# Row maxima of a second attention: one transpose for four, a join on one input, and an earlier place in the queue

**Profile.** How to read it: one execution, slowest core, us unless ns; L and a number is a source line. 1 busy time by engine, 2 the same in 40 slices (tenths; PEclk the granted TensorE clock), 3 DMA queues, 4 the chain that set the end, 5 groups by cost and what they waited for, 6 DMA issues and landing times. The chain is left out here.

```text
span 1590.7 us, 22409 instructions
## 1 busy us (share of the span) xinstructions
PE 1490.5 (94%) x8030; PEld 981.2 (62%) x8030; DVE 1022.9 (64%) x2013; ACT 821.9 (52%) x1487; POOL 292.1 (18%) x276
## 2 busy tenths in 40 slices
PE   6866999999999999999979999898999999999998
PEld 4645777676667777768868888786553333333355
DVE  5754666666666666655643433463788998899646
ACT  5324666666666666652222121223317777787854
POOL 2762111111121111100000000003310244342221
PEclk9987999999999999999979999999999999999999
DMA  4142122122121221126212110106630444430001
GB/s 140 54 183 86 57 93 68 66 69 66 64 70 64 71 99 45 31 87 197 100 53 77 62 60 20 53 5 169 185 54 5 68 82 81 82 67 15 17 12 53
DMA packets 63170, 116.57 MB, mean 73 GB/s; under 512 B 12830, under 2 KB 32414, under 8 KB 61774
## 3 DMA queue, kind: packets, MB, share of 16 engines
q1 hardware_dynamic: 62708, 114.23, 24.5%
q10 hardware_dynamic: 288, 0.79, 0.3%
q0 software_dynamic: 64, 0.11, 0.0%
HBM read 82.78 MB, written 29.66 MB: 71 GB/s over the span
## 5 line engine op out<-in xcount | busy, mean ns | idle before, releaser
L2019 DVE TENSOR_REDUCE ah_minus_half<-ah_ring 128x1 f32<-128x512 f32 x512 | 321.9, 680 | 59.8 <-PE ah_ring L1925 58.4
L995 DVE CUSTOM_DVE_ANT_0 mh_score<-mh_score,mh_mask 128x128 f32<-128x128 f32 (+7 forms) x256 | 195.9, 765 | 181.1 <-PE mh_score L806 181.0
L1989 ACT ACTIVATE ah_probs<-ah_score 128x1024 f32<-128x1024 f32 x256 | 248.6, 1023 | 69.7 <-PE ah_score L1942 69.0
L916 ACT ACTIVATE mh_probs<-mh_score,mh_minus_max 128x128 f32<-128x128 f32 (+7 forms) x256 | 189.8, 741 | 40.0 <-DVE mh_minus_max L995 35.9
L1925 PE MATMUL ah_ring<-ah_k_stack,ah_q_stack 48*128 48x512 f32 x512 | 178.5, 463 | 13.0 <-DMA ah_k_stack<-qk_scratch 4.3
L1925 PEld LDWEIGHTS ah_ring<-ah_k_stack,ah_q_stack 48*128 48x128 f32 x512 | 78.9, 187 | 172.8 <-DVE ah_minus_half L2019 160.0
L1070 POOL TENSOR_TENSOR h_lo<-mh_pe,h_hi 64x512 fp32r<-64x512 f32 x64 | 81.9, 1279 | 458.9 <-ACT h_hi L902 455.3
L1942 PE MATMUL ah_score<-ah_q_stack,ah_k_stack 49*128 49x512 f32 x512 | 155.3, 443 | 6.0 <-DMA ah_q_stack<-ah_rows 4.3
L804 PE MATMUL mh_score<-shared,h_hi 128*128 128x512 f32 (+3 forms) x384 | 151.9, 396 | 2.9 <-ACT mh_probs L916 2.9
L1957 PE MATMUL ah_mix<-ah_probs,ah_v 128*32 128x512 f32 x1024 | 139.7, 618 | 0.6 <-ACT ah_probs L1989 0.6
L806 PE MATMUL mh_score<-shared,h_lo 128*128 128x512 f32 (+3 forms) x384 | 132.9, 346 | 0.0
(11 more groups left out here) (238 smaller groups left out, 2895.9 us busy)
## 6 DMA issues: line engine op xcount, KB each, us to landing
mh_w<-in_w_pairs SPq DMA_DIRECT2D x16, 896.0 KB, 5.5
x<-in_w_inner SPq DMA_DIRECT2D x14, 768.0 KB, 4.1
pe_scratch<-fr_pe_out SPq DMA_DIRECT2D x4, 2048.0 KB, 6.6
mh_pe<-pe_scratch SPq DMA_DIRECT2D x16, 512.0 KB, 3.9
mh_spread<-inverse_scratch SPq DMA_DIRECT2D x64, 128.0 KB, 2.8
a_scratch<-mh_mixed SPq DMA_DIRECT2D x32, 256.0 KB, 2.4
x<-a_scratch SPq DMA_DIRECT2D x8, 1024.0 KB, 6.3
qk_scratch<-ai_ring SPq DMA_DIRECT2D x32, 256.0 KB, 2.6
```

The source lines that it names most:

```text
L916: nc.scalar.activation(probs[:, s % 2, 0:width], score_ps[s % 2][:, base:base + width], ACT.Exp, bias=minus_max[:, s % 4:s % 4 + 1], scale ...
L995: nc.vector.tensor_tensor_reduce(out=scores, in0=scores, in1=mask[:, S - width:S], scale=-1.0, scalar=3e38, op0=ALU.add, op1=ALU.min, accu ...
L1989: nc.scalar.activation(probs[:, 2 * (u % 2) + c, :], score_ps[c][:].rearrange("p e n -> p (e n)"), ACT.Exp, scale=MHA_SCALE).then_inc(prob ...
L2019: nc.vector.reduce_max(minus_half[:, m:m + 1], ring[:, m % 3, :], AX.X, negate=True).then_inc(max_taken, 1)
```

**Starting point.**

| what | value |
|---|---|
| time, median of 3 executions (lowest to highest) | 1592.31 us (1588.86 to 1597.08) |
| the profiled execution's own time, its span | 1592.52 us, 1590.7 us |
| granted TensorE clock, mean of the span | 0.97 |
| busy over the span: TensorE, VectorE, ScalarE | 1490.5, 1022.9, 821.9 us |
| reduction of one ring bank (line 2019) | 512 times, mean 680 ns |
| 1320 to 1360 us: TensorE, VectorE busy, granted clock | 37.63, 33.66 us, 0.96 |
| 1360 to 1400 us: the same | 37.71, 34.69 us, 0.96 |
| 1400 to 1440 us: the same | 39.09, 37.11 us, 1.00 |

**Task.**

```python
x = x + _layernorm(_L0_attn_ref(_layernorm(x), ...))      # first attention
x = x + _layernorm(_L0_ffn_ref(_layernorm(x), ...))
x = x + _layernorm(_L1_attn_ref(_layernorm(x), attn_qkvw, attn_qkvb, attn_ow, attn_ob))   # second attention
x = x + _layernorm(_L1_ffn_ref(_layernorm(x), qweight, scales, zeros, bias))

def _L1_attn_ref(x, attn_qkvw, attn_qkvb, attn_ow, attn_ob):   # B, S = 2, 256 for its own input; here 1, 1024
    qkv = (x @ attn_qkvw + attn_qkvb).reshape(B, S, 3, 32, 16)
    q, k, v = (jnp.transpose(qkv[:, :, i], (0, 2, 1, 3)) for i in range(3))
    probs = jax.nn.softmax(jnp.einsum('bhqd,bhkd->bhqk', q, k) / sqrt(16), axis=-1)
    ctx = jnp.einsum('bhqk,bhkd->bhqd', probs, v)
    return ctx.transpose(0, 2, 1, 3).reshape(B, S, 512) @ attn_ow + attn_ob
```

**Patch.** The join of the two key halves' maxima becomes one reduction by minimum over an axis of two, where it was an operation on two inputs, and it writes its 16 columns in another order (column pair, row half, tile). Four 32 by 32 transposes become one of 128 by 32, so `rows` is now 128 partitions of 32 numbers. The rows are sent with eight transfers of 8 pieces of 128 bytes where there were four of 4 pieces of 512 bytes. In the SyncE queue the rows of a group's second half come ahead of the sums of the group before and of the stack reload.

```diff
--- before.py
+++ after.py
@@ -1741,7 +1741,7 @@
         bias_f, bias_hi, bias_lo = (sb(n, [P, 2 * D // P]) for n in ("bias_f", "bias_hi_part", "bias_lo_part"))
         minus_half = sb("minus_half", [P, TOTAL])
         minus_max = [sb(f"minus_max{i}", [P, 32]) for i in range(NHALF)]
-        rows = [sb(f"rows{i}", [32, P]) for i in range(NHALF)]
+        rows = [sb(f"rows{i}", [P, 32]) for i in range(NHALF)]
 
         ring = ctx.enter_context(nc.psum_tensor("ah_ring", [P, 3, BANK], F32))
         score_ps = products.banks
@@ -1804,11 +1804,12 @@
 
             def put_max(g, half):
                 sp.wait_ge(rows_ready, NHALF * g + half + 1)
-                for head in range(4):
-                    p, c = divmod(head, 2)
-                    row = 64 * p + PARTS
-                    sp.dma_start(q_stack[g % DEPTH][row:row + 1, c, half * BANK:(half + 1) * BANK].bitcast(F32),
-                                 rows[half][4 * head:4 * head + 4, :]).then_inc(rows_in[half], 16)
+                for c in range(2):
+                    to = q_stack[g % DEPTH][PARTS:P:64, c, half * BANK:(half + 1) * BANK].bitcast(F32)
+                    by_quarter = to.rearrange("p (t k q) -> p t k q", t=4, k=4)
+                    for k in range(4):
+                        first = 32 * k + 8 * c
+                        sp.dma_start(by_quarter[:, :, k, :], rows[half][first:first + 8, :]).then_inc(rows_in[half], 16)
 
             def load_weights(k):
                 if k == 0:
@@ -1851,10 +1852,10 @@
             put_max(1, 0)
             shares.spread_inverse(sp, 0, 0)
             for g in range(1, GROUPS):
+                put_max(g, 1)
                 shares.put(sp, g - 1, 1, out, out_taken)
                 if DEPTH <= g + 2 < GROUPS:
                     reload_stacks(g + 2, range(2))
-                put_max(g, 1)
                 shares.spread_inverse(sp, g - 1, 1)
                 if g <= ND:
                     load_weights(g - 1)
@@ -1935,7 +1936,7 @@
                 if (g, u, c) == (0, 0, 0):
                     pe.wait_ge(products.v_ready, NT)
                 if j == 0 and c == 0:
-                    pe.wait_ge(rows_in[half], 16 * 4 * (g + 1))
+                    pe.wait_ge(rows_in[half], 16 * 8 * (g + 1))
                 wait(pe, probs_ready, 2 * (NUNIT * g + u) + c - 1)
                 for p in (first, 1 - first):
                     rows = stack_rows(p, PARTS + 1)
@@ -2024,18 +2025,14 @@
                     dve.wait_ge(cleared, NHALF)
                 dve.wait_ge(max_taken, HALF_MAX * (b + 1))
                 wait(dve, rows_ready, b - 1)
-                halves = minus_half[:, HALF_MAX * b:HALF_MAX * (b + 1)].rearrange("q (t c two p) -> q t c two p", c=2, two=2, p=2)
-                nc.vector.tensor_tensor(minus_max[half][:, 0:16].rearrange("q (p c t) -> q t c p", p=2, c=2),
-                                        halves[:, :, :, 0, :], halves[:, :, :, 1, :], ALU.min).then_inc(max_joined, 1)
+                halves = minus_half[:, HALF_MAX * b:HALF_MAX * (b + 1)].rearrange("q (t c two p) -> q t c p two", c=2, two=2, p=2)
+                nc.vector.tensor_reduce(minus_max[half][:, 0:16].rearrange("q (c p t) -> q t c p", p=2, c=2), halves, AX.X, ALU.min).then_inc(max_joined, 1)
 
             def turn(b):
                 half = b % NHALF
                 dve.wait_ge(max_joined, b + 1)
-                wait(dve, rows_in[half], 16 * 4 * (b // NHALF))
-                for k in range(4):
-                    quarter = slice(32 * k, 32 * k + 32)
-                    last = nc.vector.transpose(rows[half][:, quarter], minus_max[half][quarter, :])
-                last.then_inc(rows_ready, 1)
+                wait(dve, rows_in[half], 16 * 8 * (b // NHALF))
+                nc.vector.transpose(rows[half][:], minus_max[half][:]).then_inc(rows_ready, 1)
 
             for half in range(NHALF):
                 nc.vector.memset(minus_max[half][:], 0.0).then_inc(cleared, 1)
```

**Outcome.** Faster: a run takes 1.2% less time than it did.

| | before | after |
|---|---|---|
| time, median (lowest to highest) | 1592.53 us (1588.86 to 1597.08), 4 executions | 1574.16 us (1572.75 to 1576.97), 4 executions |
| ratio, 95% interval | | 0.9881 (0.984 to 0.9922), 18.9 us faster |
| the same, beside the experiments | 1591.60 us | 1577.28 us, ratio 0.9913 (0.9895 to 0.9932), 13.8 us |
| the same, a third time | 1590.40 us | 1574.12 us, ratio 0.9902 (0.9879 to 0.9924), 15.6 us |
| first exponential of the second attention starts | 1191.3 us | 1187.9 us |

The change makes the kernel 14 to 19 us faster, about 1%. The three comparisons agree within their intervals; their ratios leave out one slow execution of the kernel before (3501.68 us). In the pair of profiles 14.1 us of the 19.7 us lie between the first and the last exponential of the second attention, 3.4 us ahead of them and 2.2 us behind.

The account below looks back on a forecast made before the run. The prediction took TensorE and VectorE to bind each other through a ring of three score banks; -3 us (VectorE's saving), -7 us (stalls for rows) and +1 us (eight issues) gave -9 us, so 1583 us, range 1575 to 1592.

Parts of the forecast that it names:

- Late rows stall TensorE, worth 7 us: Second-half rows queued behind the stack reload: TensorE waits 4.3 us in four places, the clock falls; about 7 us comes back.
- VectorE's time, worth 3 us: Second attention: cheaper transposes and join save VectorE 0.7 us per half, 11 us in all, of which 3 us counts.
- The savings would add: Second attention: the separate terms were simply summed, -3 - 7 + 1 = -9 us.
- Eight issues, worth 1 us in the last half: SyncE queue: eight issues for four send rows 2.4 us later per half; only the last half feels it, 1 us.
- The join: VectorE's join of maxima, one per half: taken at 316 ns, with the one-input form put at about 0.2 us.

**Why the prediction failed: VectorE's saving counted nearly in full.**

The main cause of the 14 to 19 us is that VectorE's time counts nearly one for one once TensorE never waits for rows, and that the change makes both savings at once. With the new order alone the kernel took 1585.33 us against 1591.60, 5.9 us less by the ratio. With the cheaper transposes and join alone, in the old order and with eight transfers, it took 1592.31 us, no gain. With both it took 1577.28 us, 13.8 us less in the same job. The forecast was 1583 us, 9 us less, in a range of 1575 to 1592; 1574.16 us lies just outside it.

- **Late rows stall TensorE, worth 7 us: about right.** The forecast took 4.3 us of waits and the slow mixes behind them (a mix is the eight matmuls that weight the values; some took 1.82 us, others 0.99). Sent ahead of the reload the rows never keep TensorE waiting, and this gave 5.9 us (interval 3.2 to 8.6).
- **VectorE's time, worth 3 us: this is the term that failed.** The prediction had the saving right, 0.7 us per half (the profile shows 0.77 us before and 0.12 after, from the first transpose to the next maximum), but counted only a quarter of 11 us, since TensorE was busy 39.09 of 40 us and its matmuls waited for VectorE a mere 4.0 us. With the 0.65 us put back into the changed kernel as transposes that nobody reads it took 1581.22 us against 1574.12, 7.1 us more, where 0.65 us times the twelve halves inside the stage that have a maximum behind them are 7.8 us. About 2 of the 7.1 us can be the clock; but in a stretch of 250 us where both ran at the full clock, the padded kernel made 356 maxima and the changed one 365, which is 6.2 us of pace for 7.2 us put back. With four transposes set apart among the maxima, so without a burst of VectorE's work, and the new order, the kernel was 9.6 us slower than one with a single wide transpose and the same join, of which some 3 us can be the clock. So the cost needs no burst, though a burst may add to it. With the order changed and three of the four transposes left out, in the old layout (three quarters of the maxima are then left out), the kernel was 19.4 us faster than before. So once no wait for rows is in the way, VectorE's time counts nearly one for one.
- **How that could have been seen.** The list of waits gave 4.0 us to the matmuls of the ring, and 160.0 us in 260 places to their weight loads, both on VectorE. Much of the 160.0 us is not time lost, since matmuls ran meanwhile, and they fell only to 150.6 us; but they say how often TensorE's next step hung on VectorE. TensorE's busy share of 98% was read as TensorE at its limit, though the ends of matmuls are modelled in a profile. The count that settles it is that of the stage's own steps, both stretches at the full clock: 57 maxima in 40 us before and 60 after, with TensorE busy 39.09 and 39.22 us and VectorE 37.11 and 37.04.
- **The savings would add: wrong, and not asked.** With three transposes of four left out, in the old order and with four transfers, the gain was 2.7 us (from 6.7 us faster to 1.3 slower), and TensorE waited for rows 5.3 us. That fits a start of the second half that hangs on the queue (sums, twelve loads, rows), so that VectorE's saving is waited away; no run isolates this. It holds for the order too: between the two kernels with the cheap transposes and eight transfers it was worth 15.0 us by the medians, and 6.3 us beside the old transposes.
- **Eight issues, worth 1 us in the last half: wrong in place.** In the last half no wait for rows appeared. Behind the stack reload, where the prediction did not look because the order moves the rows away, eight transfers in place of four made the kernel before 6.2 us slower (7.8 us of waits instead of 4.3, with longer stretches at half clock). Less the 2.7 us above, that fits the zero of the cheaper transposes in the old order. In the new order eight transfers beside the old transposes gave 3.0 us instead of 5.9, a difference within the intervals.
- **The join: a small point that came out another way.** Its mean of 316 ns was read as its price. Its median was 182 ns, the one-input form takes 178, and going back to two inputs in the changed kernel cost nothing that could be measured (0.9883 against 0.9881, 0.9902 and 0.9913).

The other 3.4 us ahead of the stage and 2.2 us behind it, in the first pair of profiles, were not taken apart. Repeats of the comparison gave 13.8 and 15.6 us, so some of the 18.9 us may be spread between executions. One thing had no term in the prediction: with the new order, the two-input join and four transposes in a row, a join of about 1 us and the transposes behind it made TensorE wait 0.84 us, and in the profiles of both such kernels the clock fell behind it. In the kernel before such waits (0.83 us, twice) were followed by no fall, so what it is worth stays open.

**What to carry to other kernels.**

Where two engines hand a ring of banks to each other, judge which one sets the pace by the steps finished in equal stretches at the same clock, not by busy shares or by the waits of the matmuls. Many waits of the weight loads are a hint, and no more: they hardly fell here when the pace rose. When a stall and a slow engine lie in the same loop, ask what each saving is worth once the other is made, since a single-change test can show zero or little for a part that is worth 7 to 8 us in the whole. And a padding experiment should be checked in the timeline for the time it really adds: three wide transposes added 0.28 us where 0.65 were meant.

**What the runs showed of the hardware.**

- **Transposes of different quarters do not overlap.** Transposes of 32 by 32 that read four different quarters of the partitions started 0.21 us apart, and wide ones, which all start at partition 0, 0.10 us apart with 170 ns each; a wide one behind one of another quarter again needed the 0.21 us. The Trainium skill, page "VectorE: DVE Perf Modes", section "Two Vector instructions with no wait between them", says that an instruction whose input starts in another group of 32 partitions than the input of the last instruction that read the same memory starts only when all earlier ones have finished. The traces agree, also with a maximum out of PSUM in between: with the transposes spread, the first one, of the quarter where the join's input starts, began 0.60 us after the start of a maximum (1238.08 to 1238.68), before that maximum had ended, and the next one, of another quarter, 0.66 us after (1238.81 to 1239.47), behind its end at 1239.45. So setting such transposes apart did not make them cheaper: 0.74 us for four instead of 0.77.
- **A two-input join waits for GpSimd.** All four long joins of the kernel before (0.40 to 1.01 us) ended 0.03 to 0.05 us after a GpSimd operation on two tensors, as this one (start us, length us; GpSimd first, VectorE second):

```profile
1263.70 1.27 POOL L1553 TENSOR_TENSOR h_lo<-as_c,h_hi 64x512 fp32r<-64x512 f32 x1
```
```profile
1264.01 1.01 DVE L2028 TENSOR_TENSOR ah_minus_max<-ah_minus_half 128x16 f32<-128x16 f32 x1
```

The join ended 0.05 us after GpSimd's operation did, at 1264.97 us. In the kernel with only the queue's order changed the longest join took 1141 ns, also beside GpSimd operations on two tensors. In the kernel before with eight transfers no two-input join took over 203 ns, and one-input joins never took over 191 ns in seven kernels. The Trainium skill, page "GPSIMD Engine Reference", section "Specifications", names instructions of VectorE with two SBUF inputs as those that contend with GpSimd. The traces agree, and a rare wait of 1 us by itself cost nothing that could be measured here.
- **Behind a stall of about 1 to 2 us TensorE sometimes ran at half clock for 2 to 12 us.** Behind each of two waits for rows the eight matmuls of one mix took 1.8 us in the kernel before. In the kernel with eight transfers three mixes in a row did, after TensorE had waited 1.58 us for rows that landed at 1348.5 us. The granted clock from there to 1360.5 us was 0.50, that is 1.2 of 2.4 GHz (length, then busy time and count of TensorE, its weight loads, VectorE, ScalarE, GpSimd, then the clock):

```profile
1348.50:1360.50 12.00, 11.96 (x48) 4.43 (x48) 6.25 (x10) 6.40 (x7) 4.70 (x4) 0.50 0.24 68
```

A wait for VectorE was followed by the same: 0.84 us behind a join of 1.14 us and four transposes, then two mixes of 1.93 us, in the kernel with only the queue's order changed. Not every such wait was: in the kernel before, two of 0.83 us, at 1266 and 1290 us, left the granted clock at 1.00. That the stall brings the fall is read from the sequence and not shown by itself, and what decides whether it comes no run shows. Kernels with stalls also varied more: 1583 to 1602 us for the changed kernel in the old order, 1574 to 1579 us for the changed kernel in the same job.
